# Two layers of cross attention and experts: score operands of four heads that carry the mask and the maxima as rows

## The chip, the cores and the metric

One core of one Trainium2 chip runs the whole kernel in one launch. The time is device microseconds of that core; the profile shows one execution of its own. Engines: TensorE (PE, its weight loads PEld), VectorE (DVE), ScalarE (ACT), GpSimd (POOL) and the sync engine SP, whose queue issues most of the DMAs.

## The reference, cut to what matters

Four batches b of 512 tokens with 128 features pass through two layers. Each layer is a cross attention of 16 heads of 8 features over 77 keys (with an unattended-key mask), added to the tokens, and then a mixture of experts with the two best of 8 (layer 0) or of 4 (layer 1).

```
q, k, v   = LN(x) @ Wq, ctx @ Wk, ctx @ Wv              # 16 heads of 8 features, 77 keys
scores    = where(mask, very negative, q_h . k_h)       # [16, 512, 77] for each batch
x         = x + softmax(scale * scores) @ v_h @ Wo + bo
layer 0: x = x + sum over the best 2 of 8 experts of w * (silu(LN(x) @ w1) @ w2)
layer 1: x = LN(x + sum over the best 2 of 4 experts of w * (relu(LN(x @ w1)) @ w2))
```

## The kernel before, in words

A unit is one layer's part for one batch: a0 to a3 (attention, layer 0), m0 to m3 (experts, layer 0), b0 to b3 (attention, layer 1), f0 to f3 (experts, layer 1). `ORDER` is a list of steps written out by hand, as `peak.a0.3` or `up0.m1.4`. Every engine walks through this one list and does its own part of each step; semaphores join the parts. So the list sets the order of each engine, and one step that waits on an engine holds all that stand behind it there. Buffers that two units share are rings (`Ring`), and eight PSUM banks are given out in the order of the list.

An attention unit runs as follows. `ln`, `ln_hat` and `xhat_T` normalize and turn the tokens; `query` multiplies by the query weights in three float32r matmuls (low x high, high x low, high x high; `split3`), once for each half of 8 heads. `row_valid` (a matmul over the turned mask and a comparison on VectorE, L1268 and L1045) finds tokens for which all keys are masked; their queries are set to zero (L1053). Queries are split in a high part (ScalarE, L755) and a low part (GpSimd, L666), which lie on partitions 0 to 63 and 64 to 127 of `q_st`. `keys` writes, for each half of 8 heads, a wide operand `k_st` in which a head's rows are zero outside its own columns: high parts by VectorE (L1031), low parts by GpSimd (L657).

`peak` (16 a unit: 4 token tiles x 4 quarters of heads) multiplies queries by high key parts, 308 columns for 4 heads (L1305), adds the mask by a bf16 matmul with the identity (L1307), and VectorE takes the maximum over each head's 77 keys (L1075). `peak_T` turns the maxima; ScalarE copies them to 16 rows beside the turned mask in `shift` (L758). `scores` (10 chunks a unit, 5 a half) has the keys on the output rows and the 512 tokens as columns: three 512-column matmuls each, for low parts (L1321), high parts (L1322) and for mask and maxima through a selection matrix `pick` (L1325). ScalarE takes exp (L767). `weigh` multiplies by values, `sums`, `sums_T`, `heads_T` and `attn_out` finish.

The expert units fill TensorE between: `up0` (16 x 3 matmuls of 512 columns), `down0`, `up1`, `hid_hat`, `turn1`, `down1`. SP issues all loads at the start, one behind the other, and then only the four stores.

Of the kernel before, what the change touches and what calls it, by code (L numbers as in the profile page):

```python
# [109 lines left out]
mask.a0.0 ln.a0.0 mask_T.a0.0 ln_hat.a0.0 setup.a0.W0_T setup.a0.CTX_T setup.a0.K0_A xhat_T.a0.0 row_valid.a0.0  # L112
mask.a1.0 setup.a0.K0_B setup.a0.V0 setup.a0.CASTS setup.a0.COLS keys.a0.0 setup.a0.W1_T setup.a0.ROWS
query.a0.0 query.a0.1 keys.a0.1 setup.a0.JOINED setup.a0.JOINED_BIAS attn_bias.a0.0 ln.a1.0 setup.a0.UPS
setup.a0.K1_A peak.a0.0 peak.a0.1 peak.a0.2 peak.a0.3 peak.a0.4 peak.a0.5 mask_T.a1.0 ln_hat.a1.0 peak.a0.6
peak.a0.7 peak.a0.8 peak.a0.9 peak.a0.10 peak.a0.11 peak.a0.12 peak.a0.13 peak.a0.14 peak.a0.15 setup.a0.K1_B
setup.a0.V1 row_valid.a1.0 peak_T.a0.0 xhat_T.a1.0 keys.a1.0 keys.a1.1 scores.a0.0 values.a0.0 scores.a0.1
cast0.m0.0 scores.a0.2 scores.a0.3 scores.a0.4 query.a1.0 scores.a0.5 query.a1.1 cast0.m0.1 cast0.m0.2
cast0.m0.3 cast0.m0.4 scores.a0.6 sums.a0.0 scores.a0.7 scores.a0.8 weigh.a0.0 peak.a1.0 peak.a1.1 peak.a1.2
peak.a1.3 scores.a0.9 peak.a1.4 peak.a1.5 peak.a1.6 peak.a1.7 peak.a1.8 peak.a1.9 peak.a1.10 peak.a1.11  # L120
peak.a1.12 peak.a1.13 weigh.a0.1 peak.a1.14 peak.a1.15 sums.a0.1 sums_T.a0.0 sums_T.a0.1 mask.b0.0 peak_T.a1.0
values.a1.0 scores.a1.0 heads_T.a0.0 scores.a1.1 scores.a1.2 attn_out.a0.0 ln.m0.0 scores.a1.3 scores.a1.4
scores.a1.5 scores.a1.6 weigh.a1.0 ln_hat.m0.0 scores.a1.7 scores.a1.8 scores.a1.9 xhat_T.m0.0 values.b0.0
weigh.a1.1 sums.a1.0 keys.b0.0 keys.b0.1 sums.a1.1 up0.m0.0 sums_T.a1.0 sums_T.a1.1 up0.m0.1 up0.m0.2 up0.m0.3
cast1.f0.0 cast0.m0.5 cast0.m0.6 attn_bias.a1.0 heads_T.a1.0 cast0.m0.7 gate.m0.0 ln.a2.0 route.m0.0 up0.m0.4
up0.m0.5 up0.m0.6 up0.m0.7 down0.m0.0 up0.m0.8 mask_T.b0.0 attn_out.a1.0 ln.m1.0 down0.m0.1 down0.m0.2
ln_hat.m1.0 down0.m0.3 up0.m0.9 up0.m0.10 up0.m0.11 mask.b1.0 xhat_T.m1.0 down0.m0.4 up0.m0.12 ln_hat.a2.0
up0.m0.13 up0.m0.14 gate.m1.0 up0.m0.15 down0.m0.5 down0.m0.6 down0.m0.7 ln.b0.0 up0.m1.0 up0.m1.1 up0.m1.2
up0.m1.3 route.m1.0 up0.m1.4 down0.m1.0 up0.m1.5 ln_hat.b0.0 up0.m1.6 down0.m1.1 up0.m1.7 up0.m1.8 cast1.f0.1
cast1.f0.2 cast1.f0.3 down0.m1.2 xhat_T.b0.0 row_valid.b0.0 up0.m1.9 keys.b1.0 up0.m1.10 up0.m1.11 down0.m1.3  # L130
# [1290 lines left out]
```

## Time and profile before

| | us |
|---|---|
| median of 3 runs (400.13 to 402.33) | 401.98 |
| profiled execution | 402.56 |
| its span, first to last instruction | 400.8 |
| TensorE busy | 369.5 |
| VectorE busy | 293.6 |
| ScalarE busy | 227.0 |
| GpSimd busy | 126.1 |

Busy times are shares of the span of one profiled execution. The mean length of a matmul record overlaps the next one, so that two starts tell more of its price than its length does.

### The profile page before, as it was taken

The numbers are of one execution on the slowest core, as the hardware profiler recorded it, in microseconds if no ns is written. First come the engines' busy times: TensorE is split into PE (matmuls) and PEld (weight loads), VectorE is DVE, ScalarE is ACT, GpSimd is POOL, SyncE is SP. The second block draws the span as 40 slices with busy tenths as digits, with TensorE's granted clock in tenths as the row PEclk, the third lists the DMA queues.
The fourth block names the chain that finished last, engine by engine and source line by source line (L and its number), as shares of the span: only waits on it lengthen the run. The fifth ranks groups of instructions, "written<-read, shape, count | busy, mean of one in ns | idle before, by whom it ended". The sixth has DMA issues, their size and how long they took to land.

```text
span 400.8 us, 7343 instructions
## 1 busy us (share of the span) xinstructions
PE 369.5 (92%) x2356; PEld 296.5 (74%) x2356; DVE 293.6 (73%) x1119; ACT 227.0 (57%) x437; POOL 126.1 (31%) x162
## 2 busy tenths in 40 slices
PE   1759999999999999999999999999999999998990
PEld 1636767799998875867787978999988666586980
DVE  3698473683688869978898855478768856589995
ACT  3313737856564475465765875745743744586761
POOL 4763323140126046134322330015220232252521
PEclk9978999999999999999999999999999999999996
DMA  7491000000000000000000000000000000000001
GB/s 124 126 295 46 0 2 0 2 1 2 2 0 3 0 2 0 2 0 2 1 3 0 2 1 2 1 28 2 0 2 1 28 1 0 2 1 2 1 2 52
DMA packets 19504, 7.39 MB, mean 18 GB/s; under 512 B 10937, under 2 KB 18955, under 8 KB 19467
## 3 DMA queue, kind: packets, MB, share of 16 engines
q1 hardware_dynamic: 18332, 6.49, 6.3%
q10 hardware_dynamic: 1135, 0.45, 0.4%
q8 instruction: 19, 0.31, 0.3%
q14 instruction: 18, 0.15, 0.1%
HBM read 5.88 MB, written 1.05 MB: 17 GB/s over the span
## 4 chain that ended last, share of the span: by engine, by line
PE 77%; DVE 13%; issue 3%; SPq 3%; ACT 1%; POOL 1%; DMA 1%; POOLq 0%; ACTq 0%; DVEq 0%
PE ps L1373 14%; PE ps L1184 7%; PE ps L1188 6%; PE ps L1190 6%; PE ps L1189 6%; PE ps L1307 4%; PE ps L1325 4%; PE ps L1305 4%; PE ps L1321 4%; PE ps L1322 4%; PE ps L1336 4%; PE ps L1334 4%; PE ps L1400 4%; PE ps L1355 2%; DVE hbn L1125 2%
## 5 line engine op out<-in xcount | busy, mean ns | idle before, releaser
L1373 PE MATMUL ps<-dn,hid_T 128*128 128x128 f32 x512 | 60.9, 275 | 0.2 <-ACT hid_T L790 0.2
L1373 PEld LDWEIGHTS ps<-dn,hid_T 128*128 128x128 f32 x512 | 59.9, 192 | 1.4 <-ACT hid_T L790 0.3
L790 ACT ACTIVATE hid_T<-ps 128x512 f32<-128x512 f32 x64 | 36.2, 593 | 39.9 <-PE ps L1190 22.2
L1075 DVE TENSOR_REDUCE neg_max<-ps 128x4 f32<-128x308 f32 x128 | 51.4, 467 | 9.1 <-PE ps L1307 9.1
L767 ACT ACTIVATE prob<-ps 128x512 f32<-128x512 f32 x80 | 46.7, 596 | 11.3 <-PE ps L1325 7.4
L1116 DVE SCALAR_TENSOR_TENSOR x<-ps,comb,x 128x128 f32<-128x128 f32 x128 | 36.0, 343 | 15.9 <-PE ps L1373 15.1
L636 POOL TENSOR_TENSOR rstd<-var_e,neg_half 128x4 f32<-128x4 f32 x16 | 16.2, 1012 | 97.4 <-DVE var_e L1005 97.4
L1305 PE MATMUL ps<-k_st,q_st 128*128 128x308 f32 x128 | 42.4, 416 | 0.8 <-POOL q_st L666 0.6
L1307 PE MATMUL ps<-mask_q,ident_b 128*128 128x308 bf16 x128 | 38.8, 316 | 0.0
L671 POOL TENSOR_TENSOR hrstd<-hvar,neg_half 128x2 f32<-128x2 f32 x32 | 22.3, 697 | 41.5 <-DVE hvar L1132 41.5
L1321 PE MATMUL ps<-q_st,k_st 128*128 128x512 f32 x80 | 35.3, 442 | 0.0
L803 ACT ACTIVATE hnorm<-ps,hrstd 128x256 f32<-128x256 f32 x64 | 26.1, 473 | 14.1 <-POOL hrstd L671 14.0
L1325 PE MATMUL ps<-shift,pick 112*128 112x512 f32 x80 | 32.2, 402 | 0.2 <-ACT shift L758 0.2
L1322 PE MATMUL ps<-q_st,k_st 128*128 128x512 f32 x80 | 31.8, 398 | 0.0
L1400 PE MATMUL ps<-dn,hid_T 128*128 128x128 f32 x256 | 31.2, 277 | 0.4 <-issue 0.2
L1400 PEld LDWEIGHTS ps<-dn,hid_T 128*128 128x128 f32 x256 | 29.9, 192 | 1.5 <-ACT hnorm L803 0.5
L735 ACT ACTIVATE xhat<-x,mshift,rstd 128x128 f32<-128x128 f32 x64 | 26.3, 482 | 7.8 <-DVE mshift L1009 7.7
L666 POOL TENSOR_TENSOR q_st<-q_full,q_st 64x512 fp32r<-64x512 f32 x16 | 20.8, 1298 | 30.6 <-ACT q_st L755 30.0
L1305 PEld LDWEIGHTS ps<-k_st,q_st 128*128 128x128 f32 x128 | 26.1, 204 | 4.1 <-issue 2.3
L1188 PE MATMUL ps<-xT_hi,up_lo 128*128 128x512 f32 x64 | 27.6, 432 | 0.0
L657 POOL TENSOR_TENSOR k_st<-k_lo,own_k 128x512 fp32r<-128x512 f32 (+1 forms) x32 | 25.2, 806 | 7.1 <-PE ps L1325 4.3
L1125 DVE BATCH_NORM_STATS2 hbn<-ps 128x6 f32<-128x256 f32 x64 | 24.3, 421 | 3.6 <-PE ps L1190 3.6
(207 smaller groups left out, 794.3 us busy)
## 6 DMA issues: line engine op xcount, KB each, us to landing
x<-in_x SPq DMA_DIRECT2D x4, 256.0 KB, 3.7
hnorm<-in_L_ffn_w SPq DMA_DIRECT2D x1, 1024.0 KB, 6.2
out<-x SPq DMA_DIRECT2D x4, 256.0 KB, 2.2
hnorm<-in_L_ffn_w SPq DMA_DIRECT2D x1, 512.0 KB, 7.1
dn<-in_L_ffn_w SPq DMA_DIRECT2D x1, 512.0 KB, 5.0
mask_in<-in_mask_Bx1xSxS_ik SPq DMA_DIRECT2D x3, 154.0 KB, 4.1
mask_in<-in_mask_Bx1xSxS_ik ACTq DMA_DIRECT2D x1, 154.0 KB, 4.0
ctx_nat<-in_ctx ACTq DMA_DIRECT2D x1, 154.0 KB
```

The source lines that it names most:

```text
L767: s.activation(prob[:, prob_at.slot((u, arg))], ps[:, bank_of(kind, u, arg), :], ACT.Exp, scale=SCALE[u.layer]).then_inc(sems["exp_done"], 1)
L790: s.activation(hid_T[:, hid_at.slot((u, e)), half], ps[:, bank_of(kind, u, arg), :], ACT.Silu).then_inc(sems["silu_done"], 1)
L1075: v.tensor_reduce(neg_max[:, max_at.slot(u), t, quarter * QH:(quarter + 1) * QH], ps[:, bank_of(kind, u, arg), 0:QW].rearrange("p (h k) -> ...
L1116: ins = v.scalar_tensor_tensor(x[:, u.b, t], ps[:, bank_of(kind, u, arg), t * P:(t + 1) * P], comb[:, u.b, t, arg:arg + 1], x[:, u.b, t], ...
L1188: m(dst, w_lo, x_hi, start=True, stop=False)
L1305: m(dst, q_st[:, q_at.slot(u), half, t * P:(t + 1) * P], k_st[:, k_at.slot(u), half, 0, i * QW:(i + 1) * QW], start=True, stop=False)
L1307: m(dst, ident_b[:], spread_over(mask_q[:, mask_at.slot(u), t], QH), start=False, stop=True)\
L1321: m(ps[:, to, :], k_st[:, ks, half, 1, chunk], q_st[:, qs, half], start=True, stop=False)
L1322: m(ps[:, to, :], k_st[:, ks, half, 0, chunk], q_st[:, qs, half], start=False, stop=False)
L1325: m(ps[:, to, :], pick[:, half, chunk], shift[:, shift_at.slot(u)], start=False, stop=True)\
L1373: ins = m(ps[:, to, t * P:(t + 1) * P], hid_T[:, h, half, t * P:(t + 1) * P], dn0[:, arg, half], start=(half == 0), stop=(half == 1))
L1400: ins = m(ps[:, to, t * P:(t + 1) * P], hid_T[:, h, half, t * P:(t + 1) * P], dn1[:, arg, half], start=(half == 0), stop=(half == 1))
```

## The change

Heads are now taken in quads, 4 heads with 32 query rows. For each quad there are two operands on the token side and two on the key side. `m_top` has 109 rows: 32 high query rows and the 77 mask rows. `m_low` has 80: 32 low query rows, 32 high query rows and 16 rows of maxima. `k_top` has the quad's high keys and, under them, a one for each key in its columns; `k_low` has high keys, low keys and ones that pick a head's maximum. The columns of a pair of heads are interleaved (key, then head of the pair).

- `peak` is one float32r matmul of 109 rows and 308 columns; the maximum is read from PSUM with a step of two columns. The bf16 matmul goes.
- `scores` has two matmuls a chunk, and four for the fifth chunk of a half, which is put together from the remaining keys of two quads. `shift` and `pick` go.
- `query` is one `split3` of all 16 heads; `row_valid` goes (a fully masked token keeps its query).
- `keys` is no longer computed for each unit. In setup (K0, K1) VectorE makes high and low parts and their products with a two-column pattern, SP stores them to DRAM (`k_dram`), and for each unit nine DMAs bring them to their rows. The mask, the low query parts (four DMAs) and a second copy of the high parts come by DMA too.
- ScalarE writes the high query part once, then copies it to four quads (`q_top`), and copies the maxima four times (`q_max`).
- GpSimd's low parts of queries and keys go. It makes constants of the new operands (`const`).
- SP follows the order too: the loads stand in it as steps `load.a0.0` to `load.a0.10`, the copies at `mask_T`, `keys`, `query` and `q_copy`. The whole order is new.

```diff
-HKP = NCH * P
-QH = HALF // 2
+QUADS = 4
+QH = H // QUADS
+QD = QH * HD
+PW = 2 * KEYS
+TOP = QD + KEYS
+LOW = 2 * QD
+LOWX = LOW + H
...
+        def wait_moved(eng, name, u):
+            ring = k_at if name == "keys_moved" else m_at
+            eng.wait_ge(moved[name][ring.slot(u)], 16 * MOVES[name][1] * ring.turn(u))
...
+        def m_free(eng, u):
+            last = m_at.before(u)
+            if last:
+                wait(eng, "scores_full", last, 2 * NCH - 1)
...
+                elif kind == "setup" and arg in (K0, K1):
+                    layer = int(arg == K1)
+                    wait_part(sp, arg)
+                    sp.dma_start(k_dram[layer].rearrange("p t b k -> p t (b k)"), k_nat[:])\
+                      .then_inc(k_stored[layer], 16)
+                elif kind == "mask_T":
+                    i = m_at.slot(u)
+                    wait(sp, "mask_T_free", u, 0)
+                    m_free(sp, u)
+                    sp.dma_start(m_top[QD:TOP, i].bitcast(F32), spread_over(mask_k[:].bitcast(F32), QUADS))\
+                      .then_inc(moved["mask_moved"][i], 16)
+                elif kind == "keys":
+                    i, last = k_at.slot(u), k_at.before(u)
+                    wait(sp, "operand_made", NAMES["a0"], i)
+                    sp.wait_ge(k_stored[u.layer], 16)
+                    if last:
+                        wait(sp, "scores_full", last, 2 * NCH - 1)
+                    n = 2 * HD
+                    for to, row, part in ((k_top, 0, 0), (k_low, 0, 0), (k_low, QD, 1)):
+                        from_k = k_dram[u.layer, :, part, u.b].rearrange("(q c d) k -> c d q k", q=QUADS, c=2)
+                        for c, at, keys in ((0, 0, slice(0, PW)), (1, PB, slice(MAIN, PW)), (1, MAIN + 64, slice(0, MAIN))):
+                            sp.dma_start(to[row + c * n:row + (c + 1) * n, i, :, at:at + keys.stop - keys.start]
+                                         .bitcast(F32), from_k[c, :, :, keys]).then_inc(moved["keys_moved"][i], 16)
+                elif kind == "q_copy":
+                    i = m_at.slot(u)
+                    m_free(sp, u)
+                    wait(sp, "q_top_made", u, QUADS - 1)
+                    sp.dma_start(m_low[QD:LOW, i].bitcast(F32), m_top[0:QD, i].bitcast(F32))\
+                      .then_inc(moved["q_hi_moved"][i], 16)
+                elif kind == "query":
+                    i = m_at.slot(u)
+                    m_free(sp, u)
+                    wait(sp, "query_lo", u, arg)
+                    for q in range(QUADS):
+                        sp.dma_start(m_low[0:QD, i, q].bitcast(F32), q_lo[q * QD:(q + 1) * QD].bitcast(F32))\
+                          .then_inc(moved["q_lo_moved"][i], 16)
...
+                elif kind == "q_top":
+                    rows = slice(arg * QD, (arg + 1) * QD)
+                    wait(act, "query_hi", u, 0)
+                    m_free(act, u)
+                    s.activation(m_top[0:QD, m_at.slot(u), arg], q_hi[rows].bitcast(F32),
+                                 ACT.Copy).then_inc(sems["q_top_made"], 1)
...
-                elif kind == "peak_T":
+                elif kind == "q_max":
                     wait(act, "peak_T_full", u, 0)
-                    s.activation(shift[CROW:CK, shift_at.slot(u)], ps[0:H, bank_of(kind, u, arg), :],
-                                 ACT.Copy).then_inc(sems["peak_T_free"], 1)
+                    m_free(act, u)
+                    s.activation(m_low[LOW:LOWX, m_at.slot(u), arg], ps[0:H, bank_of("peak_T", u, 0), :],
+                                 ACT.Copy).then_inc(sems["q_max_made"], 1)
...
+                    link(v.tensor_scalar(k_hi, keys, bias, None, ALU.add))
+                    link(v.scalar_tensor_tensor(k_lo, keys, bias, k_hi.bitcast(F32), ALU.add, ALU.subtract))
+                    for part, k in enumerate((k_hi, k_lo)):
+                        ins = v.tensor_tensor(k_nat[:, part].rearrange("p (k h) -> p k h", h=2),
+                                              k.bitcast(F32).unsqueeze(2).broadcast_to([P, B * KEYS, 2]),
+                                              own_half[:].unsqueeze(1).broadcast_to([P, B * KEYS, 2]), ALU.mult)
...
-                    v.tensor_reduce(neg_max[:, max_at.slot(u), t, quarter * QH:(quarter + 1) * QH],
-                                    ps[:, bank_of(kind, u, arg), 0:QW].rearrange("p (h k) -> p h k", h=QH),
+                    v.tensor_reduce(neg_max[:, max_at.slot(u), t, quad * QH:(quad + 1) * QH]
+                                    .rearrange("p (c h) -> p c h", h=2),
+                                    ps[:, bank_of(kind, u, arg), 0:QW].rearrange("p (c k h) -> p c h k", c=2, h=2),
                                     AX_X, ALU.max, negate=True).then_inc(sems["peak_done"], 1)
...
-                    m(dst, q_st[:, q_at.slot(u), half, t * P:(t + 1) * P],
-                      k_st[:, k_at.slot(u), half, 0, i * QW:(i + 1) * QW], start=True, stop=False)
-                    m(dst, ident_b[:], spread_over(mask_q[:, mask_at.slot(u), t], QH), start=False, stop=True)\
-                        .then_inc(sems["peak_full"], 1)
+                    m(ps[:, to, 0:QW].rearrange("p (c x) -> p c x", c=2),
+                      m_top[0:TOP, m_at.slot(u), quad, t * P:(t + 1) * P],
+                      pairs_of(k_top, k_at.slot(u), quad)[0:TOP], start=True, stop=True).then_inc(sems["peak_full"], 1)
...
-                    m(ps[:, to, :], k_st[:, ks, half, 1, chunk], q_st[:, qs, half], start=True, stop=False)
-                    m(ps[:, to, :], k_st[:, ks, half, 0, chunk], q_st[:, qs, half], start=False, stop=False)
-                    m(ps[:, to, :], pick[:, half, chunk], shift[:, shift_at.slot(u)], start=False, stop=True)\
-                        .then_inc(sems["scores_full"], 1)
+                    if c < NCH - 1:
+                        parts = [(2 * half + c // 2, MAIN + 64 if c % 2 else 0, P)]
+                    else:
+                        parts = [(2 * half + 1, 64, P), (2 * half, MAIN, 64)]
+                    for quad, at, n in parts:
+                        m(ps[0:n, to, :], k_top[0:TOP, k, quad, at:at + n], m_top[0:TOP, i, quad], start=True, stop=False)
+                        ins = m(ps[0:n, to, :], k_low[0:LOWX, k, quad, at:at + n], m_low[0:LOWX, i, quad],
+                                start=False, stop=True)
+                    ins.then_inc(sems["scores_full"], 1)
```

## Rows read from the trace of the kernel before

**Rows 1.** The page's busy times: engine, us, share of the span, instructions.
```profile
PE 369.5 (92%) x2356; PEld 296.5 (74%) x2356; DVE 293.6 (73%) x1119; ACT 227.0 (57%) x437; POOL 126.1 (31%) x162
```

**Rows 2.** Windows by stretch: length, busy us of each engine, granted clock, DMA.
```profile
0.00:28.30 28.30, 13.29 (x72) 10.83 (x73) 18.22 (x56) 8.94 (x20) 16.72 (x42) 0.94 0.72 186
28.30:40.00 11.70, 11.70 (x66) 8.09 (x65) 10.58 (x31) 3.31 (x7) 4.61 (x6) 0.79 0.27 55
40.00:315.00 275.00, 274.29 (x1780) 223.34 (x1779) 200.88 (x761) 165.03 (x311) 77.37 (x85) 1.00 0.01 2
315.00:356.00 41.00, 38.33 (x209) 25.48 (x208) 26.13 (x84) 23.02 (x47) 13.19 (x14) 1.00 0.02 7
356.00:400.80 44.80, 31.84 (x237) 28.77 (x235) 37.77 (x190) 26.72 (x55) 14.26 (x17) 0.92 0.04 13
...
40.00:44.00 4.00, 4.00 (x18) 3.35 (x17) 2.64 (x7) 2.37 (x6) 0.03 (x1) 0.78 0.00 0
```

**Rows 3.** Timeline of TensorE, 321 to 331 us: start, length, engine, line.
```profile
322.35 0.40 PE L1321 MATMUL ps<-q_st,k_st 128*128 128x512 f32 x1
322.59 0.39 PE L1322 MATMUL ps<-q_st,k_st 128*128 128x512 f32 x1
...
326.47 0.41 PE L1305 MATMUL ps<-k_st,q_st 128*128 128x308 f32 x1
...
326.76 0.41 PE L1305 MATMUL ps<-k_st,q_st 128*128 128x308 f32 x1
```

**Rows 4.** Groups by line, TensorE, score matmuls: busy us, mean ns; idle before.
```profile
L1321 PE MATMUL ps<-q_st,k_st 128*128 128x512 f32 x80 | 35.3, 442 | 0.0
L1325 PE MATMUL ps<-shift,pick 112*128 112x512 f32 x80 | 32.2, 402 | 0.2 <-ACT shift L758 0.2
```

**Rows 5.** Groups by line, VectorE.
```profile
L1075 DVE TENSOR_REDUCE neg_max<-ps 128x4 f32<-128x308 f32 x128 | 51.4, 467 | 9.1 <-PE ps L1307 9.1
...
L1031 DVE TENSOR_TENSOR k_st<-k_hi,own_k 128x512 fp32r<-128x512 f32 x16 | 11.7, 730 | 2.0 <-PE ps L1325 2.0
L1053 DVE SCALAR_TENSOR_TENSOR q_full<-ps,qk_bias,valid 128x512 f32<-128x512 f32 x16 | 11.5, 743 | 4.3 <-PE ps L1190 4.3
...
L1031 DVE TENSOR_TENSOR k_st<-k_hi,own_k 128x104 fp32r<-128x104 f32 x16 | 9.6, 600 | 0.0
...
L1086 DVE TENSOR_TENSOR heads<-ps,inv 128x256 f32<-128x256 f32 x16 | 6.8, 424 | 0.6
...
L1082 DVE RECIPROCAL inv<-ps 128x32 f32<-128x32 f32 x16 | 5.6, 350 | 2.1 <-PE ps L1184 1.9
...
L1045 DVE TENSOR_SCALAR valid<-ps 128x512 f32<-128x512 f32 x8 | 5.5, 684 | 0.3 <-PE ps L1268 0.3
...
L869 DVE RECIPROCAL ginv<-gden 128x4 f32<-128x4 f32 x8 | 1.4, 178 | 0.3
...
L940 DVE TENSOR_SCALAR k_full<-ps,qk_bias 128x308 f32<-128x308 f32 x2 | 1.1, 526 | 0.0
```

**Rows 6.** Groups by line, ScalarE: query high part and maxima.
```profile
L755 ACT ACTIVATE q_st<-q_full 128x512 fp32r<-128x512 f32 x16 | 10.1, 632 | 10.2 <-DVE q_full L1053 10.0
...
L758 ACT ACTIVATE shift<-ps 16x512 fp32r<-16x512 f32 x8 | 4.7, 585 | 16.1 <-PE ps L1184 16.0
```

**Rows 7.** Timelines: an issue on SP, the first peak, the first scores.
```profile
10.03 0.43 SPq L518 DMA_DIRECT2D rows_sb<-in_L_xattn_bq  x1
...
28.35 0.46 PE L1305 MATMUL ps<-k_st,q_st 128*128 128x308 f32 x1
...
39.99 0.77 PE L1321 MATMUL ps<-q_st,k_st 128*128 128x512 f32 x1
```

**Rows 8.** The page's DMA issues: count, KB each, median us to landing.
```profile
x<-in_x SPq DMA_DIRECT2D x4, 256.0 KB, 3.7
hnorm<-in_L_ffn_w SPq DMA_DIRECT2D x1, 1024.0 KB, 6.2
...
dn<-in_L_ffn_w SPq DMA_DIRECT2D x1, 0.5 KB, 8.9
```

More of the change, by code:

```diff
@@ L59 @@
 HALF = H // 2
-HK = HALF * KEYS
-NCH = -(-HK // P)
+NCH = HALF // 2 + 1
 KA = 64
@@ L111 @@
 ORDER = steps_of("""
[L112 to L130, printed above, removed]
-query.b0.0 query.b0.1 attn_bias.b0.0 down0.m1.4 up0.m1.12 down0.m1.5 up0.m1.13 peak.b0.0 peak.b0.1 peak.b0.2
@@ new lines @@
+mask_T.a0.0 setup.a0.CASTS setup.a0.COLS xhat_T.a0.0 setup.a0.W1_T setup.a0.ROWS setup.a0.JOINED keys.a0.0
+load.a0.3 query.a0.0 peak.a0.0 peak.a0.1 peak.a0.2 peak.a0.3 peak.a0.4 peak.a0.5 peak.a0.6 peak.a0.7 peak.a0.8
+peak.a0.9 peak.a0.10 peak.a0.11 q_top.a0.0 q_copy.a0.0 peak.a0.12 peak.a0.13 peak.a0.14 peak.a0.15 q_top.a0.1
+q_top.a0.2 mask.a1.0 load.a0.4 setup.a0.JOINED_BIAS setup.a0.UPS values.a0.0 q_top.a0.3 const.a0.0 const.a0.1
+q_max.a0.0 q_max.a0.1 q_max.a0.2 q_max.a0.3 peak_T.a0.0 keys.a1.0 mask_T.a1.0 ln.a1.0 setup.a0.K1 values.a1.0
@@ new lines @@
+scores.b0.7 scores.b0.8 mask.b3.0 scores.b0.9 mask_T.a2.0 xhat_T.b1.0 sums.b0.0 sums.b0.1 weigh.b0.1 sums_T.b0.0
+query.b1.0 sums_T.b0.1 peak.b1.0 peak.b1.1 peak.b1.2 q_copy.b1.0 q_copy.a2.0 peak.b1.3 peak.b1.4 q_top.b1.0
+q_top.b1.1 q_top.b1.2 heads_T.b0.0 peak.b1.5 peak.b1.6 peak.b1.7 peak.b1.8 peak.b1.9 peak.b1.10 peak.b1.11
+q_top.b1.3 peak.b1.12 query.a2.0 q_top.a2.0 mask_T.a3.0 q_top.a2.1 q_top.a2.2 peak.b1.13 peak.b1.14 peak.b1.15
+peak.a2.0 values.b1.0 xhat_T.a3.0 q_top.a2.3 q_max.b1.0 peak.a2.1 peak.a2.2 peak.a2.3 values.a2.0 q_max.b1.1
@@ new lines @@
+peak.b2.2 peak.b2.3 up0.m3.8 up0.m3.9 up0.m3.10 peak.b2.4 peak.b2.5 peak.b2.6 peak.b2.7 up0.m3.11 out_shift.f1.0
+peak.b2.8 peak.b2.9 peak.b2.10 down0.m3.4 peak.b2.11 keys.b3.0 peak.b2.12 peak.b2.13 up0.m3.12 peak.b2.14
+up0.m3.13 up0.m3.14 peak.b2.15 down0.m3.5 out_hat.f1.0 up0.m3.15 q_max.b2.0 q_max.b2.1 peak_T.b2.0 q_max.b2.2
+q_max.b2.3 down0.m3.6 down0.m3.7 ln.b3.0 scores.b2.0 scores.b2.1 scores.b2.2 scores.b2.3 scores.b2.4 values.b2.0
+mask_T.b3.0 ln_hat.b3.0 sums.b2.0 weigh.b2.0 xhat_T.b3.0 scores.b2.5 scores.b2.6 sums_T.b2.0 query.b3.0
```

555 lines of the change are left out of this document (264 added, 291 removed).

## The prediction

> **What bounds the kernel now.** I read the page's busy times first [rows 1]. TensorE is busy 369 of 400.8 us, VectorE 294, ScalarE 227. A busy TensorE need not be TensorE at its peak, so I asked next where it stands still. The stretches say so [rows 2]: from 40 to 315 us it is idle for 0.7 us, from 315 to 356 for 2.7, at the start (0 to 28.3) for 15 and at the tail for 13, where VectorE is busy 38 of 45 us. Third, the timeline gives the price of one matmul in a dense run, start to start, which is what a removed one gives back (the mean of a record overlaps its neighbour's) [rows 3]: a 512-column one 0.235 us, a peak pair (308 columns each) 0.29 us, so one of the pair 0.145; I take 0.15. A count of the order's steps between the first scores of a0 and those of b2 at such prices gives 275 us, the length of that stretch, so TensorE's stream sets the middle, and work taken off it there is worth its full length until another engine ends last. The three groups of 512-column score matmuls cost alike though the third has 112 rows [rows 4]: rows of contraction are free, columns are paid.
>
> **The change, part by part.**
> Peaks: the bf16 mask matmul goes, its rows ride in the 109-row operand. 16 a unit: 16 x (0.29 - 0.15) = 2.24 us; for the seven units after the first 15.7 us.
> Scores: before 10 chunks x 3 matmuls = 30, after 8 x 2 + 2 x 4 = 24 (a fifth chunk is put together from two quads). 6 x 0.235 = 1.41 us a unit, eight units 11.3 us.
> Query: two halves x 3 become 3; 0.705 us, seven units 4.9 us. Row validity: one 512-column matmul, seven units 1.6 us.
> Together 33.5 us of TensorE. The first unit's part lies in the start, where TensorE isn't last.
>
> VectorE loses the key products (21.3 us), a query pass a unit (5.7) and the validity pass (5.5) [rows 5], gets two wide key passes in setup twice, and goes from 294 to about 262. GpSimd (126 us busy [rows 1]) loses its low parts and key products, gets new constants in setup, and is not on the path.
>
> ScalarE gains: a unit's query copy becomes one from PSUM (-0.66), plus four copies of high parts at about 0.63, four of maxima at 0.585 instead of one [rows 6]: -0.66 + 2.52 + 1.76 = +3.6 us a unit, 227 to 255. That is the new neighbour. Between the first scores of b0 and those of b1 the new order has 21.5 us of TensorE, 21.4 of ScalarE and 18.7 of VectorE (steps x the same rows); before, 25.7, 16.4 and 22.9. From a0's scores to the MoE of m0, and from b0's scores to a3's, the new order holds 85 us of such attention work. In the one stretch of before where all three take turns without the first MoE to fill in, 315 to 356, TensorE is busy 38.3 of 41. Giving these 85 us the same share costs 85 x (41 / 38.3 - 1) = 6.0 us. At b2 and b3 the saving (6.0 of the 33.5) meets ScalarE at 25.3 against TensorE at 25.7 us, so I count 4.0 of it: +2.0.
>
> Start: today SP has issued down to the bias rows by 10 us, the first peak matmul runs at 28.35, the first scores at 40.0 [rows 7]. After: the keys' setup matmuls end near 12 (wider splits save VectorE about 0.85 us), then a high part (0.53), a low part (as much) and two spread products of 616 columns (0.87 each by the 512-column key product) end near 15. The store to DRAM (0.63 MB) lies between the landings of 256 KB (3.7 us) and 1 MB (6.2) [rows 8]: 5 us, so 20. Nine key DMAs behind it on SP at 0.43 + 0.04 us of issue end at 24.3, landing 3.7 (6.2 for the largest): 28 to 30.5, the first peak. VectorE then paces the 16 maxima at 0.40 us (51.4 / 128, [rows 5]): 6.3, then the turn and one copy of maxima (1.3): scores near 37, three before today. Bounds: 6 us earlier if VectorE alone counts, 4 later if the loads behind stretch each landing to the 8.9 us of the slowest row [rows 8]. I take 2 earlier. Granted clock: while peaks wait for VectorE, TensorE has 0.15 of work per 0.40 us. Today the clock is at 0.78 from 40 to 44 us, right behind the first peaks, part of it at 1.2 instead of 2.4 GHz [rows 2]; with less work ahead of it I add 1 us for a0's scores. Start in all: -1.
>
> The copies by DMA: mask, low and high query parts, keys, 15 issues a unit on SP at 0.43 + 0.04 us, 7 us of a queue that had nothing in the middle; landings near 4 us [rows 7, 8]. They lie behind the peaks of the same unit (6.3 us of VectorE), so I cost them at nothing; uncovered they are a rival below.
>
> The Trainium skill (DMA: Bandwidth & Descriptors, on the anatomy of one DMA) has a fixed 2.0 us and bytes at 436 GB/s. By that the store takes 3.4 us where I take 5, and the start would be 1.6 us earlier. The landings of rows 8 are slower than that for 256 KB; the rows decide here.
>
> The maxima are now read with a step of two columns in PSUM. No row has this step. Nearest is heads<-ps, runs of 8 with gaps of 8: 0.424 us for 256 columns against 0.467 for 308 dense [rows 5], 0.83 ns a column, so gaps are free: price 0. The other end is the reciprocal with a step of 16: 0.350 for 32 columns against 0.178 for 4 elsewhere, 6.1 ns a column, but it is another operation. I take 0, by the nearer row, and keep a doubling (1.04 ns more a column, 0.32 us a peak) as a rival.
>
> Sum: 400.8 - 33.5 + 2.0 + 6.0 - 1 = 374.3 us of span. The profiled execution lasts 1.8 longer than its span and lies 0.6 over the median of the runs, so 375.5; I say 375.
>
> **Rivals.**
> Full gain: the order fills every attention stretch as today's fills its middle, and the start gains 5: 400.8 - 33.5 - 5 = 362.3, with 1.2 outside the span 363.5. For it: only 0.7 us idle in 275 [rows 2]. Against: three engines level.
> Step of two dear in PSUM: +5.1 us of VectorE a unit. a0's peaks pay all of it; in the middle VectorE had 2.8 us to spare between b0 and b1, so about 2 a unit show, six units: 375 + 5.1 + 12 = 392; if only a0 pays, 380.
> The Trainium skill (SBUF — State Buffer, on the DMA port swizzle) notes that PSUM is built in 8-byte lines of two fp32 values and that non-contiguous access slows matmuls significantly. A step of two takes one value of each line, so that rule speaks for this rival; no row here shows the step.
> ScalarE ends last: each scores phase waits for the copies of maxima (three more x 0.585 = 1.75 us) and nothing fills it: 7 x 1.75 = 12, so 387. For: [rows 6] and the level sums. Against: TensorE has the next unit's peaks to run meanwhile.
> Slower: the low and high query parts and the keys land late. SP takes its steps in order; if a key issue waits for the old unit's last scores while the next unit's query copies stand behind it, the scores wait for an issue row and a landing, 4 x 0.47 + 3.7 = 5.6 us, nothing of it under the peaks. Eight units: 45 us, 375 + 45 = 420. It decides from 27 / 8 = 3.4 us a unit. Against: peaks of 6.3 us stand between in the order. Less than that, 3.4 each, would leave the time where it is.
> The reciprocal's price per column for the maxima would make it slower too; I give it 2 in 100.
>
> **How the numbers follow.** Forecast 375 (366 to 383): 0.50. Full gain 0.17. Dear step 0.12. ScalarE 0.10. Gain eaten to within 0.5% (what a measurement of this kernel can tell from no change) 0.04. Slower 0.07, late DMAs 0.05 and maxima 0.02. Faster is the sum of the first four, 0.89. From 360 to 393 lie the forecast's case, most of the full gain, the ScalarE case and most of the dear step, 0.8 in all.
>
> **What would show it.** Peak matmuls without a bf16 partner and 0.15 us apart where VectorE lets them; 192 score matmuls, not 240; TensorE near 335 busy, ScalarE near 255, VectorE near 262; a maximum at 0.46 us (0.79: the dear step); first peak at 28 to 30.5 and first scores near 37 us; no score matmul that waits for a DMA in the middle. Wrong makes me: TensorE waits of over 3 us a unit on a DMA or on copies of maxima, a clock that falls to 1.2 GHz inside attention stretches, or a single 308-column matmul that isn't cheaper than half its pair because its weights must be loaded each time.

## The result, and the profile after

The changed kernel takes 384.34 us (median of 4 runs, 379.87 to 387.33) against 402.15 (4 runs, 400.13 to 402.51). Its executions lie at two levels, here 380 to 382 and 387; the ratio, 0.948 with the interval 0.941 to 0.955, is taken on the lower one, as are those below where nothing else is said: 5% faster. Experiments below show where the 7 us between the levels lie. The forecast was 375.0, range 360 to 393. The profiled execution is the one of 379.87, with a span of 377.8 us, 3.5 more than the forecast sum of 374.3.

Busy times on the page after, to be held against [rows 1]:
```profile
PE 335.4 (89%) x2130; PEld 271.8 (72%) x2130; DVE 271.2 (72%) x1068; ACT 248.8 (66%) x484; POOL 101.2 (27%) x110
```
TensorE is as forecast (335). ScalarE is 6 below the forecast 255; VectorE is 9 above the forecast 262, and that is the first thing to explain.

Groups by line of the kernel after (VectorE, then TensorE):
```profile
L1119 DVE TENSOR_REDUCE neg_max<-ps 128x4 f32<-128x308 f32 x128 | 51.8, 468 | 9.5 <-PE ps L1340 9.2
...
L1340 PE MATMUL ps<-k_top,m_top 109*128 109x308 f32 x128 | 30.6, 355 | 9.8 <-DMA k_low<-k_dram 6.2 <-ACT m_top L807 2.7 <-DVE neg_max L1119 0.4
...
L1361 PE MATMUL ps<-m_top,k_top 109*128 109x512 f32 x96 | 40.3, 420 | 0.0
L1362 PE MATMUL ps<-m_low,k_low 80*128 80x512 f32 x96 | 38.0, 396 | 0.0
```
A row maximum takes 468 ns with its step of two columns, 467 without [rows 5]: the step is free. The peaks wait 6.2 us for a DMA, once, at the start. The 192 score matmuls have no idle time of TensorE ahead of them: in the middle none waits for a DMA, and none for a copy of maxima.

Three marks cut the span: the first score matmul of a0, that of b2, and the end. Of before, the first is in [rows 7]; this is b2's (timeline of TensorE, kernel before):
```profile
312.95 0.48 PE L1321 MATMUL ps<-q_st,k_st 128*128 128x512 f32 x1
```
And both after:
```profile
41.03 0.47 PE L1361 MATMUL ps<-m_top,k_top 109*128 109x512 f32 x1
...
293.21 0.47 PE L1361 MATMUL ps<-m_top,k_top 109*128 109x512 f32 x1
```
The start went from 39.99 to 41.03 (+1.0), the middle from 272.96 to 252.18 (-20.8), the end from 87.85 to 84.6 (-3.3). The gain lies where it was forecast, and the start is the part that went the other way. Windows of the middle, before and after (columns as in [rows 2]):
```profile
39.99:312.95 272.96, 272.25 (x1771) 221.65 (x1770) 198.93 (x749) 163.00 (x309) 77.07 (x84) 1.00 0.01 2
```
```profile
41.03:293.21 252.18, 247.03 (x1618) 202.44 (x1616) 179.75 (x718) 184.38 (x350) 47.67 (x53) 1.00 0.21 52
```
TensorE is busy 25.2 us less there, and idle for 5.1 us where it was idle for 0.7.

The timelines of the start show why it became longer (GpSimd, SyncE's queue, VectorE, TensorE, kernel after):
```profile
14.42 5.62 POOL L676 TENSOR_SCALAR_AFFINE_SELECT k_top<-k_top 128x616 fp32r<-128x616 f32 x3
19.98 5.48 POOL L680 TENSOR_SCALAR_AFFINE_SELECT k_low<-k_low 128x616 fp32r<-128x616 f32 x2
...
14.51 0.36 SPq L602 DMA_DIRECT2D k_dram<-hid_T  x1
...
16.95 1.04 SPq L608 DMA_DIRECT2D m_top<-mask_k  x1
25.48 1.28 SPq L620 DMA_DIRECT2D k_top<-k_dram  x3
...
14.62 2.59 DVE L1016 TENSOR_SCALAR gate<-cols 128x4 f32<-128x4 f32 x1
...
17.82 2.24 DVE L1020 CAST gate_r<-gate 128x4 fp32r<-128x4 f32 x1
20.10 2.40 DVE L1021 TENSOR_TENSOR gate_r<-gate,gate_r 128x4 fp32r<-128x4 f32 x1
...
18.26 2.04 PE L1275 MATMUL ps<-flat_sb,ones 1*128 1x512 f32 x2 [3.38 <-DMA bhv_sb<-in_L_xattn_bhv]
...
31.05 4.49 PE L1340 MATMUL ps<-k_top,m_top 109*128 109x308 f32 x16 [6.23 <-DMA k_low<-k_dram]
```
The store of the keys is issued at 14.51. They could be fetched as soon as it has landed, but the first key DMA is issued at 25.48, right behind the last of the five selects that write the constant ones into the key operands. The store's own line, asked for up to 30 us, gives its landing:
```profile
L602 SPq DMA_DIRECT2D k_dram<-hid_T x1: 360/360/360, 14.5 to 14.5; - x1
...
DMA to landing us min/median/max: 2.9/2.9/2.9
```
The second layer's store, at 45.3 us beside other loads, took 5.9. SyncE itself is free from 17.99 on, after the copy of the mask, so some 7.5 us of the wait are the selects' alone. The forecast's 5 us for this store were 2.1 too many. The Trainium skill (DMA: Bandwidth & Descriptors, on the anatomy of one DMA) gave 3.4 by its fixed 2.0 us and rate, 0.5 too many here and 2.5 too few for the second store; its fit is of DMAs on GpSimd's path, and both of these were issued by SyncE.

Beside the selects three VectorE operations on 4 columns each take 2.2 to 2.6 us.

### The profile page after: what moved, and what is told of

It reads as the page before. It is cut to its first block, busy times and chain, and to the rows that moved or that the text cites. A ratio compares the mean times of both kernels' runs of the same rounds, so it can differ in the third digit from the quotient of the medians.

```text
span 377.8 us, 7018 instructions
## 1 busy us (share of the span) xinstructions
PE 335.4 (89%) x2130; PEld 271.8 (72%) x2130; DVE 271.2 (72%) x1068; ACT 248.8 (66%) x484; POOL 101.2 (27%) x110
## 4 chain that ended last, share of the span: by engine, by line
PE 71%; DVE 10%; ACT 5%; issue 5%; POOL 4%; DMA 2%; SPq 1%; POOLq 0%; ACTq 0%; DVEq 0%
PE ps L1411 12%; PE ps L1229 8%; PE ps L1438 6%; PE ps L1362 6%; PE ps L1361 6%; PE ps L1233 5%; PE ps L1235 5%; PE ps L1234 5%; PE ps L1374 4%; PE ps L1372 4%; PE ps L1340 4%; PE ps L1393 2%; DVE neg_max L1119 2%; POOL k_low L680 1%; DVE hbn L1170 1%
## 5 line engine op out<-in xcount | busy, mean ns | idle before, releaser
L1411 PE MATMUL ps<-dn,hid_T 128*128 128x128 f32 x512 | 60.5, 275 | 0.0
L832 ACT ACTIVATE prob<-ps 128x512 f32<-128x512 f32 x80 | 43.0, 602 | 4.7 <-PE ps L1362 2.4
L1161 DVE SCALAR_TENSOR_TENSOR x<-ps,comb,x 128x128 f32<-128x128 f32 x128 | 36.0, 343 | 12.5 <-PE ps L1411 11.6
L1361 PE MATMUL ps<-m_top,k_top 109*128 109x512 f32 x96 | 40.3, 420 | 0.0
L1340 PE MATMUL ps<-k_top,m_top 109*128 109x308 f32 x128 | 30.6, 355 | 9.8 <-DMA k_low<-k_dram 6.2
L1362 PE MATMUL ps<-m_low,k_low 80*128 80x512 f32 x96 | 38.0, 396 | 0.0
L1340 PEld LDWEIGHTS ps<-k_top,m_top 109*128 109x128 f32 x128 | 22.5, 206 | 16.3 <-issue 11.1
L1438 PE MATMUL ps<-dn,hid_T 128*128 128x128 f32 x256 | 30.6, 275 | 1.1 <-issue 1.1
L878 ACT ACTIVATE hid_T<-ps,cols 128x512 f32<-128x512 f32 x32 | 23.2, 787 | 5.6 <-PE ps L1438 5.0
L1092 DVE TENSOR_TENSOR xT_lo<-ps,xT_hi 128x512 fp32r<-128x512 f32 x16 | 11.0, 687 | 21.7 <-ACT xT_hi L801 21.6
L1235 PE MATMUL ps<-xT_hi,up_hi 128*128 128x512 f32 x64 | 25.2, 394 | 0.0
L1234 PE MATMUL ps<-xT_lo,up_hi 128*128 128x512 f32 x64 | 25.1, 392 | 0.0
```

The source lines that it names most:

```text
L832: s.activation(prob[:, prob_at.slot((u, arg))], ps[:, bank_of(kind, u, arg), :], ACT.Exp, scale=SCALE[u.layer]).then_inc(sems["exp_done"], 1)
L1161: ins = v.scalar_tensor_tensor(x[:, u.b, t], ps[:, bank_of(kind, u, arg), t * P:(t + 1) * P], comb[:, u.b, t, arg:arg + 1], x[:, u.b, t], ...
L1234: m(dst, w_hi, x_lo, start=False, stop=False)
L1235: return m(dst, w_hi, x_hi, start=False, stop=stop)
L1340: m(ps[:, to, 0:QW].rearrange("p (c x) -> p c x", c=2), m_top[0:TOP, m_at.slot(u), quad, t * P:(t + 1) * P], pairs_of(k_top, k_at.slot(u), ...
L1361: m(ps[0:n, to, :], k_top[0:TOP, k, quad, at:at + n], m_top[0:TOP, i, quad], start=True, stop=False)
```

## The experiments

The spans below are those of profiled executions where no other is named. The changed kernel was run again beside the first four:

**The changed kernel again** (no edit).

> The changed kernel once more, beside the others on the same chip: a ratio near 0.948. Its executions so far spread over 2% (379.9 to 387.3 us), those of before over 0.6%. If the spread comes from the start (GpSimd and VectorE side by side until 40 us), a second profile shows the start at another length and the same middle; if it comes from TensorE's clock or the middle, the stretch from the first scores of a0 to those of b2 (252.2 us in the first profile) differs.

Measured: 378.66 to 388.27 in 6 runs, two near 379, four near 387; profiled span 376.7, with a0's first scores at 39.69 and b2's at 292.07, so 252.4 between them as before (252.2), and 84.6 to the end. The 376.7 and 377.8 differ by the start: 1.3 us there, 0.2 the other way in the middle. The kernel before stayed within 400.3 to 403.8 in its 11 runs there.

**The mask matmul taken out of the kernel before**

```
-  m(dst, q_st[...], k_st[...], start=True, stop=False)
-  m(dst, ident_b[:], spread_over(mask_q[...], QH), start=False, stop=True)
+  m(dst, q_st[...], k_st[...], start=True, stop=True)
```


> The kernel before with the bf16 mask matmul of each peak left out (the maxima are then taken over masked keys too; the scores keep their mask). Price by starts: 7 units x 16 x 0.14 = 15.7 us less, 386, ratio 0.961. Price by the record's busy time (0.303): 34 us less, 0.915. VectorE paces the peaks (0.40 us a maximum against 0.29 of TensorE): no change, 1.0.

Measured: 397.18 (394.51 to 398.3), ratio 0.985, interval 0.981 to 0.989. Span 396.6; a0's scores at 42.29, b2's at 310.09: the middle is 267.8, 5.2 shorter, where 16 x 0.14 us for six units promised 13.4; the end is 1.3 shorter. The start is 2.3 longer, and that is the clock of this execution: from 28 to 44 us its granted clock is 0.50, where the kernel before has 0.78 in the last of these windows [rows 2].
```profile
36.00:40.00 4.00, 4.00 (x14) 2.00 (x13) 2.08 (x6) 0.00 (x0) 0.00 (x0) 0.50 0.00 0
40.00:44.00 4.00, 4.00 (x15) 3.07 (x15) 1.39 (x3) 1.82 (x4) 0.00 (x0) 0.50 0.00 0
```
From a1's scores to b2's, at the full clock in both, it takes 248.2 us against 252.8: 4.6 less, where five units promised 11.2. The fastest of the four executions has a span of 392.8, 8 us under the median span of the kernel before (400.8). The chain that ended last, by engine, in the page of the kernel before and then in this one's:
```profile
PE 77%; DVE 13%; issue 3%; SPq 3%; ACT 1%; POOL 1%; DMA 1%; POOLq 0%; ACTq 0%; DVEq 0%
```
```profile
PE 69%; DVE 19%; issue 4%; SPq 3%; ACT 2%; POOL 1%; DMA 1%; POOLq 0%; ACTq 0%; DVEq 0%
```
In the old order and with VectorE's old load a part of the chain passes from TensorE to VectorE, and half of the freed time or more is lost.

**The peak matmul twice in the changed kernel**

```
+  for twice in range(2):
       ins = m(ps[...], m_top[...], k_top pairs, start=True, stop=True)
```


> The changed kernel with every peak matmul run twice (same result), so one 308-column matmul a peak is given back. If TensorE's stream sets the middle at the price of starts: 7 units x 16 x 0.15 = 16.8 us more, up to 20 with the first unit. If the peaks lie under VectorE (0.40 us a maximum) or ScalarE: under 5 us more. If a record's mean were the price (0.355): 40 us more.

Measured: 394.24 (394.03 to 395.15), ratio to the kernel before 0.981, interval 0.977 to 0.984. Span 392.1, 14.3 to 15.4 over the changed kernel's two profiled spans. The line, against 30.6 us above:
```profile
L1341 PE MATMUL ps<-k_top,m_top 109*128 109x308 f32 x256 | 46.7, 324 | 10.4 <-DMA k_low<-k_dram 6.3 <-ACT m_top L807 2.9 <-issue 1.1
```
16.1 us more of this line, and nearly all of it is in the span. 12.5 us are in the middle, 2.6 behind b2's scores. So a peak matmul costs about its full length here, while the matmul taken out of the kernel before gave back some four tenths of its length in the middle.

**Six more score matmuls a unit**

```
-  m(ps[0:n, to, :], k_top[...], m_top[...], start=True, stop=False)
+  for twice in range(2 if c < 3 else 1):
+      m(ps[0:n, to, :], k_top[...], m_top[...], start=True, stop=c < 3 and twice == 0)
```


> The changed kernel with six more score matmuls in each unit: in three of the five score passes of each half the matmul of m_top with k_top is issued twice, and the first result is overwritten. That puts back the count of 30 score matmuls a unit that the kernel before has. Theory that the forecast's price by starts holds (0.235 us for a matmul of 512 columns): 48 x 0.235 = 11.3 us, 7 units of them before the last, so the span grows from 377-378 by 9 to 12 us to 387-390. Rival that the score passes are paced by ScalarE's exps and the six matmuls removed were worth little: +0 to +4 us, 378 to 382.

Measured: 391.76 (389.52 to 394.3), ratio 0.976, interval 0.971 to 0.981; span 390.2, 12.4 to 13.5 more for 48 matmuls. That is 0.26 to 0.28 us each, over the 0.235 of a dense run. The excess is the clock's: from a0's to a1's scores, where six of them lie, it takes 3.5 us more, with a granted clock of 0.50 from 40 to 44 us; from a1's to b2's scores, at the full clock, 6.9 us more for thirty, 0.23 each. None of it was hidden.

**Each exp in two, then in four**

```
-  s.activation(prob[...], ps[...], ACT.Exp, scale=...)
+  for part in range(4):            # two halves in the first of these runs
+      s.activation(prob[..., part * P:(part + 1) * P], ps[..., part * P:(part + 1) * P], ACT.Exp, scale=...)
```


> The changed kernel with each of its 80 exps issued as two of 256 columns each, so that ScalarE alone gets more work. By the profile of the changed kernel an exp takes 0.60 us on 512 columns; with a fixed part of about 0.2 us each, ScalarE's busy time goes from 249 to about 265 us. Theory that TensorE's stream sets the middle and the 24 us that the change won: ScalarE has room, a few of the 80 delays land on a waiting TensorE, +2 to +6 us over the changed kernel's profiled span of 377 to 378, so 379 to 384. Rival that ScalarE ends last in the attention stretches (the rival of the forecast with 387): nearly the whole added time lands, +12 to +16 us, so 390 to 394.

> The changed kernel with each exp issued as four of 128 columns. The halves added far less than was thought: 160 halves held ScalarE for 48.4 us where 80 whole exps held it for 43.0, so a further instruction costs about 0.067 us, and quarters should add 3 x 80 x 0.067 = 16 us, to about 59 us of exps and 265 of ScalarE in all. With the halves 5.4 us of added work moved the end by about 2 us (379.0 against 376.7 to 377.8). Theory that TensorE's stream sets the middle: again under half of it lands, +4 to +8 us, span 381 to 385 (388 to 393 in executions with the late clock). Rival that ScalarE is itself the bound in the attention stretches: +12 to +16 us, 389 to 393 (396 to 401).

Groups by line, ScalarE, after, then halves, then quarters:
```profile
L832 ACT ACTIVATE prob<-ps 128x512 f32<-128x512 f32 x80 | 43.0, 602 | 4.7 <-PE ps L1362 2.4
```
```profile
L834 ACT ACTIVATE prob<-ps 128x256 f32<-128x256 f32 x160 | 48.4, 408 | 5.8 <-PE ps L1365 3.7 <-PE ps L1377 1.5
```
```profile
L834 ACT ACTIVATE prob<-ps 128x128 f32<-128x128 f32 x320 | 57.7, 352 | 1.8 <-PE ps L1365 1.1 <-PE ps L1377 0.7
```
The halves took 387.66 (381.02 to 388.89). They cost 5.4 us, not the 16 expected (0.2 us per instruction was wrong, it is 0.07), and their execution of 381.02 has a span of 379.0. The quarters add 14.7 us of exps; 388.04 (384.87 to 391.17), ratio 0.963, interval 0.958 to 0.969 (with one execution of the upper level in it, 390.42), span 382.6: 4.8 to 5.9 more. So 0.3 to 0.4 of each microsecond put on ScalarE reaches the end; 3.1 us of the rise are in the middle, where six of the eight units' scores lie. ScalarE is not the bound, and not off the path either.

**Each row maximum in two**

```
-  v.tensor_reduce(neg_max[... 4 heads], ps[..., 0:QW] ..., AX_X, ALU.max, negate=True)
+  for c in range(2):
+      v.tensor_reduce(neg_max[... 2 heads], ps[..., c * PW:(c + 1) * PW] ..., AX_X, ALU.max, negate=True)
```


> The changed kernel with each of the 128 row maxima on VectorE issued as two, for two heads each (154 columns each instead of 308). VectorE's busy time rises by about 128 x 0.1 to 0.15 = 13 to 19 us from 271. Theory that the new order keeps VectorE off the path in the middle: a few us, +2 to +6, span 380 to 384, with the first operand's 16 maxima at the start lengthened by 1.6 to 2.4 of it. Rival that the maxima pace the peak stretches as they do in the kernel before (0.40 us between peak pairs there): +12 to +18 us, span 390 to 396.

Measured: 383.69 (382.95 to 385.31), ratio 0.956, interval 0.953 to 0.959. Span 381.8, 4.0 to 5.1 more for 7.6 us of maxima:
```profile
L1120 DVE TENSOR_REDUCE neg_max<-ps 128x2 f32<-128x154 f32 x256 | 59.4, 306 | 7.1 <-PE ps L1341 7.1
```
About 0.6 of it reaches the end. 2.1 us of the rise are in the middle, where 5.7 of the 7.6 were added, so 0.4 there; 1.0 are behind b2's scores, no more than that stretch differs by itself (84.6 in the changed kernel, 83.6 with the selects per head, 85.9 with the transposes at the start), the rest ahead of a0's.

**The selects per head**

```
-  own = k_top[:, i, :, at:at + 2 * n].rearrange("p q (k h) -> p q k h", h=2)
-  g.affine_select(out=own, ..., pattern=[[0, QUADS], [-1, n], [0, 2]], ...)
+  for h in range(2):
+      own = k_top[:, i, :, at:at + 2 * n].rearrange("p q (k h) -> p q h k", h=2)[:, :, h]
+      g.affine_select(out=own, ..., pattern=[[0, QUADS], [-1, n]], ...)
```
(and the same for k_low: ten selects of half the columns each, where there were five)

> The changed kernel with the ones of the key operands set by selects of one head at a time (10 of half the columns, innermost run along the keys) instead of 5 whose innermost run is the two heads of a pair. Theory A, the short innermost run makes GpSimd slow (4.5 ns a column in the trace of after, where selects with runs of 64 took 1.3 in before): the selects of operand 0 take about 4 us instead of 11.1, VectorE's four-column operations beside them fall from 2.2 to 2.6 us to under 1, the first peak comes at 25 to 26 us instead of 31.05, and the time falls by 4 to 6 us. Theory B, the step of two elements or the float32r type makes it slow: selects as long as before, no change or 1 us more. Theory C, the store of the keys to DRAM sets the first peak anyway: selects short, first peak at 29 or later, under 2 us gained.

Measured: 372.53 (371.4 to 381.0), ratio 0.925, interval 0.921 to 0.928, span 370.4. Timelines of GpSimd, VectorE and TensorE:
```profile
13.16 2.40 POOL L677 TENSOR_SCALAR_AFFINE_SELECT k_top<-k_top 128x308 fp32r<-128x308 f32 x6
15.53 1.79 POOL L682 TENSOR_SCALAR_AFFINE_SELECT k_low<-k_low 128x308 fp32r<-128x308 f32 x4
...
13.70 0.26 DVE L1018 TENSOR_SCALAR gate<-cols 128x4 f32<-128x4 f32 x1
...
14.64 0.18 DVE L1022 CAST gate_r<-gate 128x4 fp32r<-128x4 f32 x1
14.86 0.34 DVE L1023 TENSOR_TENSOR gate_r<-gate,gate_r 128x4 fp32r<-128x4 f32 x1
...
24.17 2.14 PE L1342 MATMUL ps<-k_top,m_top 109*128 109x308 f32 x7 [1.97 <-ACT m_top L809]
```
The same ones are written in 4.2 us instead of 11.1, with twice the instructions: 0.48 us for 308 columns whose innermost run is 77 long, 2.76 for 616 in runs of two. The first peak moves from 31.05 to 24.17, the first scores to 34.03; the middle (252.8) stays, the end is 1.0 shorter (83.6). The three VectorE operations fall to 0.26, 0.18 and 0.34.

**Small loads ahead of the key store, and a wait of its own for k_top** (on top of the selects per head)

```
-  ... mask.a0.0 setup.a0.K0 load.a0.2 setup.a0.V0
+  ... mask.a0.0 load.a0.2 setup.a0.K0 setup.a0.V0
-  MOVES = {"keys_moved": ("keys", 3 * 3), ...
+  MOVES = {"top_moved": ("keys", 3), "keys_moved": ("keys", 2 * 3), ...    # first peak: top_moved; first scores: keys_moved
```


> The kernel with the selects per head, and two more edits at the start: the five small loads that the JOINED matmuls wait for are issued ahead of the key store on SyncE, not behind it, and the first peak waits for the three key transfers into k_top alone (the six into k_low are waited for by the first scores). In the kernel with the selects per head TensorE waited 2.8 us for the last small load before JOINED (17.35), and the first peak stood at 24.17, with the last key transfer issued at 22.2. Theory: the query moves up by about 2.5 us and the first peak to 21.5-22.5; the span goes from 370.4 to about 368 to 369. Rival: the first peak is held by the key store and transfers or by the slower clock after a shorter pause, and nothing moves: 370 to 371.

Measured: 368.32 (367.82 to 374.96), ratio 0.918, interval 0.916 to 0.920: the fastest version. Its profiled execution is the one of 374.96, span 372.9; the others have spans of 365.4 to 367.1. The first peak is at 20.28, earlier than expected; TensorE's wait for the last small load is gone. And this profile shows the upper level. Windows of this kernel (columns as in [rows 2]) and two of its matmuls:
```profile
16.00:20.00 4.00, 1.68 (x10) 1.16 (x9) 1.80 (x4) 2.80 (x5) 3.85 (x6) 1.00 0.62 184
20.00:24.00 4.00, 3.72 (x16) 3.03 (x16) 3.30 (x9) 1.63 (x8) 3.52 (x10) 0.72 0.49 119
24.00:28.00 4.00, 4.00 (x18) 3.17 (x18) 3.52 (x12) 0.00 (x0) 0.00 (x0) 0.50 0.78 159
...
40.00:44.00 4.00, 4.00 (x12) 1.00 (x12) 0.00 (x0) 0.59 (x1) 0.00 (x0) 0.50 0.00 0
44.00:48.00 4.00, 4.00 (x19) 3.41 (x18) 1.35 (x3) 2.77 (x5) 0.00 (x0) 0.80 0.00 0
...
31.09 0.63 PE L1365 MATMUL ps<-m_top,k_top 109*128 109x512 f32 x1
...
46.43 0.40 PE L1366 MATMUL ps<-m_low,k_low 80*128 80x512 f32 x1
```
The granted clock is 0.50, the level of 1.2 GHz, from 24 to 44 us, although TensorE is busy without a gap from 24 on (the windows left out, 28 to 40, have 4.00 busy and 0.50 too). Score matmuls start 0.43 us apart at 31 and 0.23 apart at 46. From a0's to a1's first scores it takes 28.3 us here, 21.3 in the first profile of the changed kernel, and from a1's to b2's 231.0 against 230.9: nearly the whole difference between the levels, 7 us, is the clock's late return. The closest pair says the same: the next experiment's profile has this order with ten more transposes, its first scores at 30.07 (here 30.09), the full clock from 32 us on, and a span of 366.4, 6.5 shorter, of which 6.4 lie between a0's and a1's scores.

The granted clock on record does not always show this. In the profile with halved exps, of an execution of the upper level (388.89), it reads 1.00 while score matmuls start 0.43 us apart:
```profile
40.00:44.00 4.00, 4.00 (x12) 3.23 (x12) 3.48 (x12) 2.84 (x9) 1.02 (x1) 1.00 0.29 69
...
42.02 0.63 PE L1364 MATMUL ps<-m_top,k_top 109*128 109x512 f32 x1
42.45 0.63 PE L1365 MATMUL ps<-m_low,k_low 80*128 80x512 f32 x1
```
The distance of the starts is the surer sign.

**Transposes that nothing needs, in the waits of the start**

```
+  def keep_busy(dst, n):
+      for _ in range(n):
+          turn_square(dst, ident[:])
   # early small loads: 10 before a0's first peak
   # changed kernel: 12 before the small loads' wait, 24 before a0's first peak
   # kernel before: 20 before the wait of K1_A
```


> The kernel with the early small loads, and ten more transposes of the identity on TensorE between the first query and the first peak, in the bank that the first peak then overwrites; they are needed by nothing and fill a wait of 2.6 us (17.7 to 20.3) in which TensorE has no work. In the kernel without them the granted clock is 0.54 over 20 to 40 us behind this wait, and in its profiled execution score matmuls start every 0.43 us from 30.1 to 44, against 0.23 once the clock is back. Theory that the wait is what lowers the clock: it stays at 1.00 over 20 to 30 us, every execution has its span at or under the 365.4-367.1 of the faster ones, and the execution of 372.9 does not come back. Rival that the clock falls whatever TensorE does there: spans of both sizes again, and 1 to 2 us more where the transposes run past the wait.

> The changed kernel itself with transposes of the identity in two waits of the start that nothing needs: 12 before the small loads have landed (wait of 3.4 us, 14.9 to 18.3) and 24 before the first peak (wait of 6.2 us, 24.8 to 31.05). Theory that these waits lower the clock and that its late return makes the difference between executions of 377-378 and of 385-386: the clock stays near 1.00 in 16 to 41 us, the matmuls there run at full rate, the first scores come no later than 41 and all executions lie at 375 to 378. Rival: both sizes come back, or all lie at 377 to 379 since the selects, and not the clock, set the time of the first peak; the lower of the two sizes would then stay as it is, 376 to 378.

> The kernel before with 20 transposes of the identity in its own wait of 5.0 us on TensorE (22.5 to 27.4, ahead of the second layer's key projection). Its granted clock is 0.59 and 0.56 over 24 to 32 us and 0.78 over 36 to 44 us. Theory that the clock costs the kernel before little, since its executions lie close together: 399 to 401 us, -0 to -2 us. Rival that it too would gain from a busy wait, as much as the changed kernel: -3 to -6 us, 396 to 399; the comparison of the two kernels would then hold a part that is only the clock.

Measured: 371.3 (367.61 to 374.55), ratio 0.916; three executions in six lie at 373.5 to 374.6 all the same. The changed kernel: 386.49 (380.85 to 387.8), five of six at the upper level. The kernel before: 401.17 (10 runs, 400.3 to 402.19), ratio 0.9985, interval 0.9966 to 1.0005, no change. The theory that these waits alone lower the clock was not borne out. Windows of the changed kernel with the transposes:
```profile
16.00:20.00 4.00, 1.99 (x8) 1.04 (x8) 3.90 (x3) 0.60 (x1) 4.00 (x3) 1.00 0.45 144
20.00:24.00 4.00, 2.02 (x6) 1.67 (x7) 2.83 (x5) 0.36 (x1) 4.00 (x2) 0.55 0.04 14
...
28.00:32.00 4.00, 2.18 (x11) 2.13 (x11) 1.68 (x5) 0.00 (x0) 4.00 (x3) 0.83 0.67 160
...
40.00:44.00 4.00, 4.00 (x11) 3.14 (x11) 3.33 (x12) 1.97 (x4) 1.02 (x1) 0.50 0.32 76
```
They kept the clock at 1.00 to 20 us (0.50 and 0.61 in 16 to 20 in the two profiles without them) and brought it back for a while near 30, but it fell again and was at 1.2 GHz while the first scores ran. The test is not a clean one: TensorE is still idle for about half of three of these windows, because the transposes are done before the waits end. So whether keeping TensorE busy throughout would cure it is neither shown nor refuted, and what decides when the clock comes back stays open.

## Why the prediction was right, and where it was wrong

**What bounds the kernel: right.** Work added to TensorE in the changed kernel reaches the end whole (both doublings), work on VectorE to about 0.6 (0.4 in the middle), on ScalarE to 0.3 to 0.4.

**The prices by starts: right for this kernel.** Peaks at half a pair and scores at 0.235 us give the size of what was measured when the work was put back: 14.3 to 15.4 us for the peaks (15.7 for seven units, 17.9 for eight by the forecast's price), 12.4 to 13.5 for the scores (11.3), with some 2 us of slow clock in it. But the peaks' 15.7 is not a property of the operand alone. The same removal in the old order is worth 5.5 us by the medians and about 8 by the fastest execution. The forecast took the removal at its full length "until another engine ends last" and never asked whether the old order was already at that point in the peaks. The rest of the gain came with the new order and the lighter VectorE; no run separates these two.

**The attention stretches: right in sum.** Between a0's and b2's scores the steps of the forecast come to -27.5 + 6.0 = -21.5 us, measured -20.8; behind b2's, -6.0 + 2.0 = -4.0, measured -3.3. By the windows of the middle the two terms are 25.2 us less of busy TensorE and 4.4 more of idle, where the forecast had 27.5 and 6.0: both some 2 us too large, in opposite directions. The +8 for balanced engines were a share borrowed from another stretch, not a mechanism, and that their sum hit so closely is in part luck; the end also differs by 1 us from kernel to kernel without an edit in it.

**The start: wrong.** The step that failed is the sentence that GpSimd "gets new constants in setup, and is not on the path". The forecast let the key DMAs follow the store; they followed the selects, by some 7.5 us. Measured +1.0 instead of -1. With the selects shortened and nothing else, the first scores stand at 34.03, 5.7 to 7.0 us earlier, and the span is 6.3 to 7.4 shorter: 372.5, and 375 would have been too high. The first peak at 31.05 stands only just outside the forecast 28 to 30.5 because I had made it wait for slow transfers instead: 5 us for a store that took 2.9, and 3.7 to 6.2 for the landing of key DMAs that by the page take 1.9. The two errors partly cancelled. The remaining 2 us between the last maximum (37.9) and the scores (41.03; 1.3 had been allowed) fell on the slow clock and the four copies of maxima (2.0 us); no run tells these two apart.

**VectorE at 271, not 262: the same cause.** With the selects short it is busy 263 us. Two small operations ended when a select ended: the one at 14.62 at 17.21, the first select at about 17.18 (14.42 + 2.76); the one at 17.82 at 20.06, the third select at about 20.04. The third small operation ended at 22.50, 0.25 us before its select. The Trainium skill (SBUF — State Buffer, Who interferes with whom) says that GpSimd and VectorE share one pair of ports, that tensor_scalar and cast can take it in a two-port mode, and that whoever issues first holds it for the whole instruction while the other is blocked. The trace agrees for the first two operations to 0.03 us. For an operation with two inputs in SBUF, as the third is, the section says only that it contends with a GpSimd instruction that reads SBUF; the trace has it at 2.40 us beside a select and at 0.34 without. I did not weigh this when I made the forecast. ScalarE's 6 us under the forecast are for the most part the exps, 43.0 us where the kernel before has 46.7; its copies cost what was forecast, 0.63 and 0.57 us each.

**The clock: wrong in size.** I allowed 1 us. The profiled execution has it back at about 40 us. In others it comes back later: with the small loads early at about 45 us, against 31 with the ten transposes, and the 14 us in between cost 6.5. And the median of 384.3 is the middle of one execution at either level. The 4.5 us from 379.9 to 384.3 are this.

**The DMA copies: right.** No wait for one in the middle, so the slower rival (420) did not happen. Nothing was run that made the copies later or more; that they have room is read from the waits alone.

**The step of two: right, at 0.** The rule of the Trainium skill (SBUF — State Buffer, on the DMA port swizzle) that spoke for the dear step says what non-contiguous PSUM access does to matmuls; VectorE's read shows 468 ns against 467. The ScalarE rival (387) is refuted by the score matmuls, none of which waits for a copy of maxima, and by the exps in quarters; full gain (363.5) by the 4.4 us of idle time in the middle and by the start, though with selects, loads and clock in order the kernel stands at 365.4 to 367.1 of span, close to that rival.

## What to carry to other kernels

Setup instructions on an engine that is idle in the middle can be on the path at the start: give each a price from a row with the same shape, innermost run included, and write down which DMA waits for it. A term worked out from TensorE's starts is what the removal is worth in an order that can use it; take the mirror experiment, work put back into the new kernel, beside the removal from the old one, before crediting it to the operand. And when one profiled execution and the median differ by more than the runs of the kernel before scatter, look for the stretch in which matmuls start twice as far apart, in the experiments too, before a price is read from them.
